# Hybrid block on eight cores: SiLU of the layers through the hyperbolic tangent of GELU's table set, the odd cores' program in one piece, new orders

### What is the reference?

```python
def mamba(x):                      # D_INNER 256, D_STATE 16, D_CONV 4
    x_b, z = split(x @ W_in)
    xc = silu(causal_conv(x_b))
    delta, B, C = project(xc)      # delta = softplus(... + b_dt)
    h_t = exp(delta * A) * h_(t-1) + delta * B * xc      # along 1024 tokens
    return (sum_s(C * h) + D * xc) * silu(z) @ W_out

def ffn(x):                        # ternary weights, 128 -> 512 -> 512 -> 512 -> 128
    h = silu(x @ w1.T * w1_s) * (x @ w2.T * w2_s)
    h = gelu(h @ h1.T * h1_s)
    h = gelu(h @ h2.T * h2_s)
    return h @ w3.T * w3_s

x = x + mamba(layernorm(x))
x = x + ffn(layernorm(x))
x = x + attention(layernorm(x))    # only the first 16 tokens get more than the bias
x = x + ffn(layernorm(x))
```

### What does the change do?

SiLU in the layers (`si`) becomes tanh(u/2), from the table set in which GELU is; a new step of VectorE, `mt`, makes (tanh + 1) * u of it, and the halves of the two scales are folded into constants made once (`half`, `both`). The odd cores' list is no longer cut in a near and a far piece, and its code stands ahead of the even cores'. All lists of both roles are in new orders. The warming entries of TensorE's lists (`C.warmN`, N mod 10 products that are not used) become fewer: the odd cores' only one, `C.warm105`, is gone, and of the even cores' eight two are left. The SiLU of the scan's front (`sx`, `sz`) stays in its own set.

```diff
-            e.br_eq(is_first, 0, on_true=f"near_{k}", on_false=f"__if_{k}_true")
-            with nc.body(f"near_{k}", valid_engines=[e.engine]):
-                e.sem_inc(arrived, 1)
-                near()
-                e.br(f"__if_{k}_false")
-            for half, program in (("true", first), ("false", second)):
-                with nc.body(f"__if_{k}_{half}", valid_engines=[e.engine]):
-                    if program is first:
-                        e.sem_inc(arrived, 1)
+            e.br_eq(is_first, 0, on_true=f"second_{k}", on_false=f"first_{k}")
+            for name, program in (("second", second), ("first", first)):
+                with nc.body(f"{name}_{k}", valid_engines=[e.engine]):
+                    e.sem_inc(arrived, 1)
                     program()
                     e.br(f"role_{k}_end")
...
-NEAR = {"pe": 40, "act": 7, "dve": 5, "pool": 1}
...
                 def si(q, k):
-                    tables("silu")
+                    tables("gelu")
                     F, m = FFN(q, k // MT), k % MT
                     act.wait_ge(*E.after(f"{q}.gp{k}"))
                     act.wait_ge(*E.after(f"{q}.vp{k}"))
-                    ended(act.activation(F.t[:, m, :], F.slot[m % 2], ACT.Silu, scale=col("s1", m)), q)
+                    act.wait_ge(*V.after("C.half"))
+                    ended(act.activation(F.t[:, m, :], F.slot[m % 2], ACT.Tanh, scale=half_s1[:, m:m + 1]), q)
...
+                def half(_, k):
+                    dve.wait_ge(cols_in, 16)
+                    ended(dve.tensor_scalar(half_s1[:, :], C[:, slice(*COL_AT["s1"])], 0.5, None, ALU.mult), "C")
+
+                def both(_, k):
+                    dve.wait_ge(*V.after("C.half"))
+                    ended(dve.tensor_tensor(both_s[:, :], half_s1[:, :], C[:, slice(*COL_AT["s2"])], ALU.mult), "C")
+
+                def mt(q, k):
+
+                    F, m = FFN(q, k // MT), k % MT
+                    dve.wait_ge(*S.after(f"{q}.si{k}"))
+                    ended(dve.scalar_tensor_tensor(F.t[:, m, :], F.t[:, m, :], 1.0, F.slot[m % 2], ALU.add, ALU.mult), q)
+
                 def mu(q, k):
                     F, m = FFN(q, k // MT), k % MT
-                    dve.wait_ge(*S.after(f"{q}.si{k}"))
                     dve.wait_ge(*E.after(f"{q}.vp{k}"))
-                    ended(dve.scalar_tensor_tensor(F.t[:, m, :], F.up[m % 2], col("s2", m), F.t[:, m, :], ALU.mult, ALU.mult), q)
+                    dve.wait_ge(*V.after(f"{q}.mt{k}"))
+                    dve.wait_ge(*V.after("C.both"))
+                    ended(dve.scalar_tensor_tensor(F.t[:, m, :], F.up[m % 2], both_s[:, m:m + 1], F.t[:, m, :], ALU.mult, ALU.mult), q)
```

ScalarE's list of an odd core, from the first norm of a layer on, before and after (the rest of the orders is left out):

```diff
-B.dec7 B.dec6 B.cc6 B.cc7 A.si0 A.si1 A.si2 A.si3 A.ge1 A.gt1 A.gt0 A.ge0 A.gt3 A.ge3 A.gt2 A.ge2 B.fs0 B.fl0 B.fr0 B.si1 B.si0
-B.si3 B.si2 A.gg0 A.gg2 A.gg1 B.gt1 A.gg3 B.gt0 B.ge3 B.ge1 B.ge0 B.gt3 B.gt2 B.ge2 A.fs1 A.fl1 A.fr1 B.gg3 B.gg1 B.gg0 B.gg2
-A.si4 A.si5 A.si6 A.si7 B.fs1 B.fl1 B.fr1 A.gt5 A.gt4 A.gt7 A.ge7 A.ge4 A.ge5 A.ge6 A.gt6 B.si4 B.si5 B.si6 B.si7 A.gg4 A.gg5
-B.gt4 A.gg7 B.ge4 B.ge5 B.gt7 A.gg6 B.gt5 B.ge6 B.gt6 B.ge7 B.gg4 B.gg7 B.gg5 B.gg6
+B.cc6 A.fl0 A.fr0 B.cc7 A.si1 A.si0 A.si2 A.si3 B.fs0 B.fl0 B.fr0 A.gt1 A.ge2 A.gt2 A.ge1 A.ge3 A.ge0 A.gt3 A.gt0 B.si0 B.si1
+A.gg0 A.gg1 B.si2 B.si3 A.gg3 A.gg2 B.gt1 B.ge1 B.gt0 B.ge3 B.gt3 B.ge0 B.gt2 B.ge2 A.fs1 B.gg1 B.gg0 B.gg2 B.gg3 A.fl1 A.fr1
+B.fs1 B.fl1 B.fr1 A.si4 A.si5 B.si5 B.si4 A.si6 B.si7 B.si6 A.si7 B.ge4 B.gt4 B.gt5 B.ge7 B.gt7 B.ge6 B.gt6 B.ge5 A.gt5 A.ge5
+A.ge4 A.gt4 B.gg4 B.gg5 A.ge7 A.gt7 A.ge6 A.gt6 B.gg7 B.gg6 A.gg5 A.gg4 A.gg7 A.gg6
```

More of the change, by code:

```diff
@@ L59 @@
     "pe": """
[L60 to L67, removed]
@@ L68 @@
-A.dn0 T.pt2 B.gp5 T.diff B.vp5 B.gp4 B.vp4 T.att2 B.vp7 T.ow B.gp7 B.vp6 B.gp6 A.fm1 A.fv1 B.h4 B.h7 B.h6 A.gp5 A.vp4 A.vp5
-A.gp4 B.hh4 B.hh7 A.vp7 A.gp7 A.gp6 A.vp6 B.hh6 A.h4 A.h7 A.h6 B.dn1 A.hh4 A.hh6 A.hh7 A.dn1
+C.taps S.cent M.cent S.var M.var S.px0 S.px1 C.warm1 S.pz0 S.pz1 C.warm5 M.px0 S.xp M.px1 S.dt1 S.dt0 M.pz0 M.pz1 S.B S.C M.xp
+M.dt0 M.dt1 N.px0 N.px1 N.pz0 N.pz1 N.xp A.B0 A.C0 S.sum A.B1 N.dt1 N.dt0 A.C1 C.count A.B2 A.C2 A.B3 A.C3 A.sum0 A.sum1 A.B4
+A.C4 A.B5 A.C5 A.sum2 A.sum3 A.B6 A.C6 S.out A.sum4 A.B7 A.sum5 A.C7 B.B0 B.C0 S.fm0 S.fv0 B.B1 B.C1 S.vp1 S.vp0 S.gp1 S.gp0
@@ new lines @@
+B.B2 B.C2 B.B3 A.sum6 S.vp3 S.vp2 A.sum7 S.gp3 S.gp2 B.C3 B.sum0 B.sum1 S.h0 B.sum2 B.C4 B.B4 A.out B.B5 S.h3 S.h2 B.sum3 B.C5
+B.B6 B.sum4 B.C6 S.hh0 B.B7 B.sum5 B.C7 S.hh2 S.hh3 A.fm0 S.dn0 A.fv0 B.sum6 T.co T.vo T.ci B.sum7 T.vi A.vp0 A.vp1 A.gp1 A.gp0
+T.q T.k T.v B.out T.kk T.vv B.fm0 T.ck A.vp3 T.vk A.gp2 A.vp2 A.gp3 B.fv0 T.vit T.rep T.qq0 B.gp0 T.cq0 B.vp1 B.vp0 B.gp1 T.vq0
+B.gp2 B.vp2 A.h0 B.gp3 B.vp3 T.logit0 A.h3 A.h2 B.h0 B.h2 T.pt0 B.h3 T.att0 T.qq1 T.cq1 T.vq1 B.hh0 A.hh0 B.hh3 B.hh2 A.hh2
@@ L70 @@
+A.hh3 T.logit1 A.dn0 B.dn0 T.pt1 B.fm1 T.att1 B.fv1 T.qq2 T.cq2 T.vq2 T.logit2 B.gp5 B.vp5 B.gp4 B.vp4 T.pt2 T.diff T.att2 B.vp7
+B.gp7 B.gp6 B.vp6 T.ow A.fm1 A.fv1 B.h4 B.h6 A.vp4 A.vp5 A.gp4 A.gp5 B.h7 A.vp6 A.gp6 A.vp7 A.gp7 B.hh4 A.h4 A.h7 A.h6 B.hh6
+B.hh7 A.hh4 A.hh7 A.hh6 B.dn1 A.dn1
 """,
     "act": """
-C.aexp S.sq S.ln S.rs S.sx1 S.sx0 S.sz1 M.sq S.sz0 M.ln M.rs S.ab1 S.ab0 S.se S.sl C.rest0 M.sx1 M.sx0 C.rest1 M.sz1 M.sz0
-S.exps M.ab1 M.ab0 M.re1 M.se M.re0 M.sl N.sx1 C.rest2 C.rest3 N.sx0 N.sz1 A.dec0 A.cc0 A.dec1 A.dec2 N.sz0 A.cc1 A.dec3 A.cc2
@@ L74 @@
[L74 to L81, removed]
+C.aexp S.sq M.sq S.ln S.rs M.ln S.sx0 S.sx1 M.rs S.sz0 S.sz1 C.rest0 C.rest1 M.sx0 M.sx1 S.ab1 S.ab0 C.rest2 S.se C.rest3 S.sl
@@ new lines @@
+M.sz1 M.sz0 S.exps M.re0 M.ab0 M.ab1 M.re1 M.se M.sl N.sx0 N.sx1 N.sz0 N.sz1 A.cc0 A.dec0 A.dec1 N.ab1 N.ab0 N.re0 N.re1 N.se
+A.cc1 N.sl A.dec2 A.dec3 A.dec4 A.cc2 A.dec5 A.cc3 A.dec6 A.cc4 A.dec7 A.cc5 B.dec0 A.cc6 B.dec1 A.cc7 B.dec2 S.fs0 S.fl0 B.cc0
+S.fr0 B.dec3 B.cc1 S.si1 S.si0 B.cc2 B.dec4 S.si3 S.si2 B.cc3 B.dec5 S.gt1 B.cc4 S.ge1 S.ge0 S.gt0 B.dec6 S.gt2 S.ge2 S.gt3
+S.ge3 B.cc5 B.dec7 B.cc6 S.gg1 S.gg0 B.cc7 S.gg2 S.gg3 A.fs0 A.fl0 T.sqo A.fr0 T.lno T.rso T.sqi T.lni T.rsi A.si1 A.si0 B.fs0
@@ new lines @@
+T.sqk T.lnk B.fl0 T.rsk B.fr0 A.si2 A.si3 T.sqq0 B.si0 T.lnq0 B.si1 T.rsq0 B.si2 B.si3 A.ge1 A.gt1 A.gt0 A.ge0 A.ge3 A.gt3
+T.exp0 A.ge2 B.gt1 B.ge0 B.ge1 B.ge3 B.gt3 B.ge2 B.gt2 B.gt0 T.sqq1 A.gt2 T.lnq1 T.rsq1 B.gg1 B.gg0 A.gg0 A.gg1 B.gg3 B.gg2
+A.gg2 A.gg3 T.exp1 B.fs1 B.fl1 T.abs T.sqq2 B.fr1 T.lnq2 T.rsq2 T.exp2 B.si5 B.si4 B.si7 B.si6 A.fs1 A.fl1 A.fr1 B.gt5 A.si4
+B.ge4 B.ge5 B.ge7 B.gt6 B.gt7 A.si6 B.gt4 A.si5 B.ge6 A.si7 B.gg4 B.gg5 A.gt4 A.ge4 A.ge5 A.gt7 A.ge7 A.gt5 A.gt6 A.ge6 B.gg6
@@ L82 @@
+B.gg7 A.gg4 A.gg5 A.gg7 A.gg6
 """,
     "dve": """
[L84 to L95, removed]
+C.pick C.half C.both C.conv C.aneg S.norm C.wh0 C.wh1 M.norm C.wh2 C.wh3 S.bhi S.bdr S.blo S.re1 S.re0 C.some S.dl S.sd1 S.sd0
@@ new lines @@
+S.dx M.bdr M.bhi M.blo S.su0 S.su1 S.ss0 S.ss1 S.sg0 S.sg1 M.dl M.dx A.u0 N.bhi N.bdr N.blo A.scan0 S.y1 A.u1 A.scan1 A.u2
+A.keep0 N.dl A.scan2 A.keep1 A.keep2 N.dx A.u3 A.scan3 C.known A.keep3 S.y0 A.u4 A.scan4 A.u5 A.keep4 S.yz A.scan5 A.keep5 A.u6
+A.scan6 A.u7 A.scan7 A.keep6 A.keep7 B.u0 S.res B.scan0 S.fn0 S.fh0 B.u1 S.fx0 B.scan1 B.u2 S.mt1 S.mt0 S.mu1 S.mu0 S.hi0 S.lo0
+S.hi1 S.lo1 B.scan2 A.y0 A.y1 B.u3 S.mt2 S.mt3 S.mu2 S.hi2 S.lo2 S.mu3 S.hi3 S.lo3 B.scan3 A.yz B.u4 S.ll1 B.scan4 S.ll0 B.u5
@@ new lines @@
+B.scan5 S.ll3 S.ll2 B.u6 B.scan6 A.res B.u7 B.scan7 S.fres0 A.fn0 T.no A.fh0 A.fx0 B.y0 B.y1 T.ni T.qa T.ka B.yz T.k T.q T.v
+A.mt1 B.res T.vi T.kz A.mt0 A.mu1 A.mu0 A.hi1 A.hi0 A.lo1 A.lo0 T.visb T.nk B.fn0 B.fh0 B.fx0 T.qz0 T.vrep A.mt2 A.mt3 B.mt0
+A.mu3 B.mu0 A.mu2 A.hi3 A.hi2 A.lo3 A.lo2 B.hi0 B.lo0 B.mt1 B.mu1 B.hi1 B.lo1 T.nq0 B.mt2 B.mt3 T.mx0 B.mu2 B.mu3 B.hi2 B.hi3
+T.sub0 B.lo2 B.lo3 A.ll3 A.ll1 A.ll0 T.sm0 T.rc0 T.prb0 T.ptc0 B.ll1 T.atc0 T.qc0 B.ll3 T.qz1 B.ll2 B.ll0 A.ll2 T.nq1 T.mx1
@@ L96 @@
+T.sub1 A.fres0 T.sm1 T.rc1 T.prb1 B.fres0 T.ptc1 T.atc1 T.qc1 T.df1 T.qz2 B.fn1 T.nq2 B.fh1 B.fx1 T.mx2 T.sub2 T.sm2 T.rc2
+T.prb2 T.ptc2 T.ma B.mt5 T.atc2 B.mt4 B.mu5 B.mu4 B.hi5 B.hi4 T.lim T.brk T.kp T.old T.sel B.mt7 T.xatt B.mt6 B.mu7 B.mu6 B.hi7
+B.hi6 B.lo5 B.lo7 B.lo6 B.lo4 A.fn1 A.fh1 A.fx1 A.mt4 A.mu4 A.hi4 A.lo4 B.ll5 B.ll7 A.mt6 A.mu6 A.mt5 A.hi6 A.lo6 A.mu5 A.hi5
+A.lo5 B.ll4 B.ll6 A.mt7 A.mu7 A.hi7 A.lo7 A.ll4 A.ll7 A.ll5 A.ll6 B.fres1 A.fres1
 """,
     "pool": """
-S.pad C.wl0 M.hist C.wl1 C.wl3 C.wl2 S.cut A.g0 A.g1 A.pa0 A.g2 A.pa2 A.g3 T.bd1 A.g4 A.pa4 A.g5 A.g6 A.pa6 T.qpad A.g7 B.g0
@@ L99 @@
-B.pa0 B.g1 B.g2 B.g3 B.pa2 B.g4 A.ob T.cgroup B.g5 T.bd2 B.pa4 B.g6 B.pa6 B.g7 T.bd0 T.kblk B.ob T.vblk1 T.vblk0
+S.pad M.hist T.qpad T.bd1 T.bd0 T.bd2 C.wl0 C.wl1 C.wl2 C.wl3 T.cgroup S.cut A.g0 A.pa0 A.g1 A.g2 A.g3 A.pa2 A.g4 A.pa4 A.g5
+A.g6 A.g7 B.g0 B.pa0 A.pa6 B.g1 B.g2 B.pa2 B.g3 B.g4 B.pa4 B.g5 B.g6 B.pa6 A.ob B.g7 B.ob T.kblk T.vblk1 T.vblk0
 """,
@@ L103 @@
     "pe": """
[L104 to L111, removed]
```

(32 more changed lines are left out.)

37 lines of the change are left out of this document (17 added, 20 removed).

### What does the profiler show before the change?

One profiled execution on the slowest core, in us unless ns is written; L12 is line 12 of the kernel. 1 busy time (PEld: TensorE's weight loads), 2 busy tenths in 40 slices (PEclk: granted clock), 3 DMA queues, 4 the chain that ended last, 5 costly groups with the idle time before them and its releaser, 6 DMA issues. The chain is left out here.

```text
span 202.1 us, 2284 instructions; the slowest of 8 cores (189.2 to 202.1 us)
## 1 busy us (share of the span) xinstructions
PE 155.0 (77%) x646; PEld 104.6 (52%) x646; DVE 133.7 (66%) x283; ACT 132.3 (65%) x248; POOL 91.9 (45%) x54
## 2 busy tenths in 40 slices
PE   4899996952285344776889549879896989899993
...
DVE  0040036679999999967999959999854814556430
ACT  2151677699999988873257405374558779797951
POOL 1009992059997894985866443544412000000000
PEclk9979995576559655559999975799999999999999
...
DMA packets 1976, 5.17 MB, mean 26 GB/s; under 512 B 227, under 2 KB 867, under 8 KB 1956
## 3 DMA queue, kind: packets, MB, share of 16 engines
...
...
## 5 line engine op out<-in xcount | busy, mean ns | idle before, releaser
L555 POOL TENSOR_TENSOR U<-U,cs 128x1024 f32<-128x1024 f32 x16 | 37.7, 2360 | 25.6 <-DVE U L970 16.6
L547 POOL TENSOR_TENSOR EP<-EP,one_role 128x1024 f32<-128x1024 f32 x14 | 32.7, 2371 | 14.6 <-ACT EP L706 14.6
L1258 PE MATMUL PS<-U,M 128*128 128x512 f32 x64 | 32.7, 641 | 0.2 <-issue 0.2
L1258 PE MATMUL PS<-front_rounded,pick 96*128 96x256 f32 x64 | 21.4, 431 | 10.6 <-ACT cs L730 8.4
L625 ACT ACT_TABLE_LOAD x19 | 24.4, 1283 | 7.8 <-issue 4.9
L720 ACT ACTIVATE A<-front,a_neg 128x256 f32<-128x256 f32 x64 | 26.9, 498 | 3.2 <-DVE U L970 3.2
L730 ACT ACTIVATE cs<-PS 128x512 f32<-128x512 f32 x16 | 9.5, 592 | 24.5 <-PE PS L1258 22.4
L1258 PEld LDWEIGHTS PS<-front_rounded,pick 96*128 96x128 f32 x64 | 14.0, 249 | 21.6 <-issue 20.7
L1258 PE MATMUL PS<-fa,WH 128*128 128x256 f32 x160 | 22.9, 291 | 1.6 <-DVE fa_t L1044 1.1
L1258 PE MATMUL PS<-front,M 128*128 128x256 f32 (+2 forms) x32 | 14.7, 577 | 10.5 <-ACT front L670 5.0
L970 DVE TENSOR_TENSOR_SCAN U<-A,state,PS 128x256 f32<-128x256 f32 x32 | 21.3, 726 | 2.1 <-issue 1.9
...
## 6 DMA issues: line engine op xcount, KB each, us to landing
...
```

Source lines behind the costliest of these rows:

```text
L547: ended(pool.tensor_tensor(EP[:, n % NE, :, :], EP[:, n % NE, :, :], FP.dx[:, :, :], ALU.mult), "P")
L555: ended(pool.tensor_tensor(u, u, c, ALU.mult), h)
L1258: return te.matmul(out, w, x, start=start, stop=stop, **kw)
```

### What were the times without the change?

| | us |
|---|---|
| three timed runs | 204.18, 204.84, 205.99 (median 204.84) |
| span of the profiled execution, slowest core (core 3, odd) | 202.1 |
| spans of the even cores in it | 189.2 to 194.2 |
| spans of the odd cores in it | 199.4 to 202.1 |

### What was expected?

The odd cores' program was taken to set the end, with TensorE's idle time in their layers, some 6 us, as the ceiling. Sum: 204.8 - 3 (layers) - 2.5 (start) = 199.3 us, range 195.5 to 204.0.

### Did it help?

New time over old: 1.171, so slower.

The changed kernel takes 239.76 us (median of 4 runs, 239.55 to 240.64) where the kernel before took 205.25 us beside it: a ratio of 1.171, 95% interval 1.165 to 1.177. It is 34.5 us slower, far on the other side of the forecast.

The account below looks back on a forecast made before the run.

Parts of the forecast that it names:

- the orders of the scan: Scan stage, ahead of the layers: the new orders of the engines' lists were counted as zero.
- the table loads that they save: Odd cores' layers from 138 us: five ScalarE table loads instead of twelve, 3 to 4 us off the chain of waits.
- The even cores leave room, so only the odd program counts: End of the kernel: odd core 3 spans 202.1 us, even core 0 189.2 us, so only shortening the odd program helps.
- The layers gain 3 us net, loads saved less products added: Odd cores' layers: table loads saved, less the additional VectorE product, give about 3 us.
- 1.5 us for the product: Layers: the additional VectorE product shows only at each layer's first tile, about 0.4 us four times, 1.5 us.
- The wait of ScalarE at the start gives back 2.5 us: Odd cores' start: 4.90 us ahead of the first SiLU load; one piece returns about 2.5 us at the end.
- The way to the other side: Orders hold work behind another half's wait, TensorE starves, clock falls, code arrives late: about 207 us; slower by over 1%: 0.11.

### Why was the prediction wrong?

The forecast was 199.3 us, 5.5 us faster; the kernel took 239.8 us, 34.5 us slower. The main cause is the new orders of the engines' lists. With everything changed but the orders the kernel takes 210.1 us; with the new orders in the layers only, 229.0 us; with all of them, 239.8 us. So 29.6 of the 34.5 us come with the orders: 18.9 us in the layers and another 10.8 us ahead of them. The other 5 us come with the additional VectorE product of the new SiLU (210.4 us with that exchange alone).

**The step that failed: the orders of the scan were counted as zero, and those of the layers only by the table loads that they save.** A program whose engines run fixed lists has its overlap in the lists. The forecast counted the loads in ScalarE's new list (five instead of twelve in the odd cores' layers, and the trace has five) and took the rest of the overlap as given. But the list that brings both halves' norms together also brings both halves to the same point, and TensorE, the engine that bounds the layers, has little to do in between. With the old orders TensorE was idle for 12.1 us in the layers of an even core at a mean clock of 0.94; with the new ones for 19.9 us at 0.84. Its clock is low in and behind the stretches in which it waits: 0.70 from 185 to 195 us and 0.50 from 195 to 205 us, where it ran 27 products in 10 us. That the orders cost this time is shown by exchanging them; which wait costs how much of it is read from the traces only.

The forecast for the scan's orders gave no reason for the zero. They cost 10.8 us on top of the layers' orders, and they also have four more table loads on an odd core (11 instead of 7) in place of saving any. On core 0 the first scan starts at 53.9 us, where it starts at 45.1 us with the same code and the old orders.

The Trainium skill, page "ScalarE: Activation LUTs", section "Table sets: the hidden batching unit", has the rule to batch activations by set and not by function. By that rule the new list of the odd cores' layers is the better one, and the count of loads there agrees: with the new SiLU in both, seven with the old orders and five with the new ones on core 1. The time doesn't: these layers take 66.4 us with the old orders and 75.1 us with the new ones (all orders ahead of them old), as TensorE bounds the stage and pays in waits for what ScalarE saves. The Trainium skill, the same page, section "Rules for kernel authors", has a budget of about 2.7 us for a switch of the set. The traces here show less: each load took 1.283 us, and in the rows from 186.59 us on core 1 one step ends at 187.01 us and the next starts behind the load at 188.32 us, 1.31 us for the whole switch.

**The even cores leave room, so only the odd program counts: true before the change only.** The even cores ended 8 to 13 us earlier. But their lists were rewritten too, and the forecast has no term for them. Core 0 took 48.6 us more and ended at 237.8 us, the odd cores at 221.5 to 228.4 us. The room of the role that isn't the slowest holds only as long as nothing of it is changed.

**The layers gain 3 us net, loads saved less products added: wrong in sign, and wrongly added up.** The forecast's own terms, 3 to 4 us for the loads less 1.5 us for the product, give 1.5 to 2.5 us and not 3. With only the SiLU exchanged and the old orders the kernel took 210.4 us against 204.9 us, ratio 1.023 (1.016 to 1.031), with five loads fewer on the odd cores. The length of the product was well sized (0.41 us in the trace, 0.4 us assumed). What failed is how often it shows: once per layer, hidden otherwise by VectorE's free half. It stands in the path of each tile, tanh, product, product, split into a high and a low part, and TensorE waits for the end of that path: on core 1 its products waited for the split for 2.3 us where none did before, its weight loads for 4.3 us instead of 1.0 us. TensorE may write the next tile over this one's results only behind the last of these VectorE products, as before, and that one now comes a product later. The layers of core 1 took 65.7 us instead of 60.8 us. On core 0 they took 91.8 us instead of 80.5 us, with the mean clock at 0.89 instead of 1.00.

**The wait of ScalarE at the start gives back 2.5 us: not at the end.** The wait of 4.9 us (core 3) ahead of the odd cores' first SiLU load went away, as said. But with only the branch changed to one piece the time stayed where it was (204.78 us against 204.92 us). On core 1 the load stood 5.0 us earlier (15.44 against 20.46 us), then ScalarE waited 2.54 and 2.75 us for TensorE's input products, and the next load stood at 32.06 us instead of 30.57 us: the wait had run beside TensorE's work, and the gain was gone by the next load. What was not foreseen is the other side. The code of the even cores lies behind the odd cores', and their first table load started at 6.94 us instead of 2.67 us, their first scan at 47.0 us instead of 40.6 us. In that kernel their room hides this; in the changed kernel, where the even cores set the end, its price is open.

**The way to the other side was named, and priced too low.** The forecast named orders that put both norms ahead of any GELU tile, a TensorE that starves and a clock that falls, and gave 207 us for it, about 2 us above the time before, without a working. These three are what the traces show; the size was 34.5 us, as such gaps stand in several stages and in both roles.
